# Weighting eight experts on ScalarE and summing y on TensorE in a recurrent attention and expert block

### Which function is being tuned?

```python
xn = _layernorm(x, axis=-1)
# attention: 16 heads of 8, q1, k1, q2, k2 rotated
s1 = jnp.einsum('bqhd,bkhd->bhqk', q1, k1)
s2 = jnp.einsum('bqhd,bkhd->bhqk', q2, k2)
pattern = jnp.where(causal[None, None], s1 / D * (s2 / D), 0.0)
y = jnp.einsum('bhqk,bkhd->bqhd', pattern, v).reshape(B, T, C)
s = y @ Wout.T
# experts: softmax gate, the two largest, their weights normalised
x_experts = jnp.einsum('btd,edm->btem', xn, We)
x_sel = jnp.take_along_axis(x_experts, top_idx[..., None], axis=2)
f = jnp.sum(x_sel * top_w[..., None], axis=2)
x = x + s * silu(f)
```

### Which lines change?

ScalarE weights all eight experts instead of four; the first four are weighted at the end of its step, behind the copy of yT. wF is laid out with the expert innermost, so that ScalarE writes with a stride of eight elements and VectorE's sum over experts reads without a stride. VectorE no longer forms y. TensorE transposes the eight slices of qZ, each with a stride of eight elements, and accumulates them in PSUM. qZ gets a second buffer.

```diff
-        qZ = sb("qZ", [P, H * ZF])
-        y = sb("y", [P, C])
+        qZ = two("qZ", [P, H * ZF])
-        wF = sb("wF", [P, E, C])
+        wF = sb("wF", [P, C, E])
...
-            def transpose_y(at):
-                pe.wait_ge(y_ready, at(1))
-                pe.transpose(p_y[:, 0:P], y[:, :], ident).then_inc(y_mm, 1)
+            def transpose_y(at, c):
+                for half in range(2):
+                    pe.wait_ge(qZ_ready[half], at(1))
+                terms = qZ[c % 2][:, :].rearrange("p (hd i) -> p i hd", i=D)
+                for i in range(D):
+                    mm = pe.matmul(p_y[:, 0:P], terms[:, i, :], ident, start=(i == 0), stop=(i == D - 1),
+                                   is_transpose=True)
+                mm.then_inc(y_mm, 1)
...
-            def weigh(at, first):
-                act.wait_ge(wgt_ok, at(1))
-                act.wait_ge(f_mm[1], at(1))
-                if not first:
-                    act.wait_ge(f_ready, at(0))
-                for e in range(EB):
-                    mul = nc.scalar.activation(wF[:, EB + e, :], p_f[1][:, e * C:(e + 1) * C], ACT.Copy,
-                                               scale=wgt[:, EB + e:EB + e + 1])
-                mul.then_inc(wF_ready[1], 1)
+            def weigh(at, half, first=False):
+                if half == 0:
+                    act.wait_ge(wgt_ok, at(1))
+                    if not first:
+                        act.wait_ge(f_ready, at(0))
+                act.wait_ge(f_mm[half], at(1))
+                for e in range(half * EB, (half + 1) * EB):
+                    mul = nc.scalar.activation(wF[:, :, e], p_f[half][:, (e - half * EB) * C:(e - half * EB + 1) * C],
+                                               ACT.Copy, scale=wgt[:, e:e + 1])
+                mul.then_inc(wF_ready[half], 1)
...
             def step(at, c, first, last):      # ScalarE
-                weigh(at, first)
+                weigh(at, 1)
...
                 nc.scalar.mul(yT[:, :], p_y[:, 0:P], 0.5 / (D * D)).then_inc(yT_ready, 1)
                 if in_first(at) and c < NW:
                     copy_w_hi(c)
+                if not last:
+                    weigh(after(at, 1), 0)
...
-            def weigh(at):                      # VectorE
-                dve.wait_ge(wgt_ok, at(1))
-                dve.wait_ge(f_mm[0], at(1))
-                nc.vector.tensor_tensor(wF[:, 0:EB, :], p_f[0][:, :].rearrange("p (e m) -> p e m", e=EB),
-                                        wgt[:, 0:EB].unsqueeze(2).to_broadcast([P, EB, C]),
-                                        ALU.mult).then_inc(wF_ready[0], 1)
...
-                nc.vector.tensor_reduce(f[c % 2][:, :], wF[:, :, :].rearrange("p e m -> p m e"), AX.X,
+                nc.vector.tensor_reduce(f[c % 2][:, :], wF[:, :, :], AX.X,
                                         ALU.add).then_inc(f_ready, 1)
...
                 dve.wait_ge(z_mm[half], at(1))
+                if half == 0 and not is_peeled(at, 0, 2):
+                    dve.wait_ge(y_mm, at(-1))
...
-            def sum_y(at, first):
-                for half in range(2):
-                    dve.wait_ge(qZ_ready[half], at(1))
-                if not first:
-                    dve.wait_ge(y_mm, at(0))
-                nc.vector.tensor_reduce(y[:, :].rearrange("p (h d) -> p h d", h=H),
-                                        qZ[:, :].rearrange("p (h d i) -> p h d i", h=H, i=D), AX.X,
-                                        ALU.add).then_inc(y_ready, 1)
```

More of the change, by code:

```diff
@@ L166, in attention_moe_kernel @@
         state_ready = sem("state_ready")
-        y_ready, f_ready, g_ready = sem("y_ready"), sem("f_ready"), sem("g_ready")
+        f_ready, g_ready = sem("f_ready"), sem("g_ready")
         f_tanh_ok = sem("f_tanh_ok")
@@ L492, in step @@
                     scores(nxt, m, 1)
-                transpose_y(at)
+                transpose_y(at, c)
                 if last:
@@ L595, in _ @@
             mask_state(now, 0, True)
+            weigh(now, 0, True)
             def step(at, c, first, last):
@@ L858, in times_q1 @@
                 dve.wait_ge(z_mm[half], at(1))
+                if half == 0 and not is_peeled(at, 0, 2):
+                    dve.wait_ge(y_mm, at(-1))
                 q1 = rot[c % 2][:, half * HB * D:(half + 1) * HB * D].rearrange("p (s i) -> p s i", i=D)
                 nc.vector.tensor_tensor(
-                    qZ[:, half * BANK:(half + 1) * BANK].rearrange("p (s d i) -> p s d i", d=D, i=D),
+                    qZ[c % 2][:, half * BANK:(half + 1) * BANK].rearrange("p (s d i) -> p s d i", d=D, i=D),
                     p_z[half][:, :].rearrange("p (s d i) -> p s d i", d=D, i=D),
@@ L910, in _ @@
             moments(after(now, 2))
-            weigh(now)
             dve.wait_ge(stats_ok, 3)
@@ L966, in step @@
                 times_q1(at, c, 1)
-                sum_y(at, first)
                 if in_first(at) and c < NW:
@@ L975, in step @@
                 if not last:
-                    weigh(nxt)
                     mask_scores(nxt, m)
```

### What did one profiled run look like?

How to read it: one execution, slowest core, us unless ns; L and a number is a source line. 1 busy time by engine, 2 the same in 40 slices (tenths; PEclk the granted TensorE clock), 3 DMA queues, 4 the chain that set the end, 5 groups by cost and what they waited for, 6 DMA issues and landing times. The chain is left out here.

```text
span 347.3 us, 11112 instructions
## 1 busy us (share of the span) xinstructions
PE 309.8 (89%) x4008; PEld 183.9 (53%) x4008; DVE 316.4 (91%) x831; ACT 167.1 (48%) x676; POOL 230.8 (66%) x373
## 2 busy tenths in 40 slices
PE   5997999989998899889999899898998899988983
PEld 2342655555655555555655455555655455655542
DVE  1769799899998999989998999989999999999993
ACT  2344355455444544555545455445545545554540
POOL 2456488667765776667767677767866677667642
PEclk9998799999999999999999999999999999999997
DMA  7700000000000000000000000000000000000000
GB/s 193 171 2 4 8 2 10 9 10 8 10 10 0 8 8 8 8 8 8 0 8 8 8 8 8 8 0 8 8 8 8 8 8 6 1 9 9 9 9 15
DMA packets 11442, 5.50 MB, mean 16 GB/s; under 512 B 1440, under 2 KB 11424, under 8 KB 11424
## 3 DMA queue, kind: packets, MB, share of 16 engines
q1 hardware_dynamic: 10592, 5.06, 5.5%
q10 hardware_dynamic: 832, 0.20, 0.3%
HBM read 3.16 MB, written 2.10 MB: 15 GB/s over the span
## 5 line engine op out<-in xcount | busy, mean ns | idle before, releaser
L384 PE MATMUL bank<-kv,s2m 64*64 64x64 f32 x2048 | 74.3, 223 | 0.0
L384 PEld LDWEIGHTS bank<-kv,s2m 64*64 64x64 f32 x2048 | 65.5, 136 | 16.6 <-issue 12.8
L640 POOL TENSOR_TENSOR kv<-rot,vl 128x1024 f32<-128x1024 f32 x32 | 62.4, 1951 | 2.5
L830 DVE TENSOR_REDUCE f<-wF 128x128 f32<-128x1024 f32 x32 | 61.8, 1930 | 0.0
L370 PE MATMUL bank<-q2Th,k2T 32*64 32x256 f32 x512 | 52.5, 398 | 3.4 <-ACT q2Th L578 0.3
L632 POOL TENSOR_TENSOR rot<-trig 128x128 f32<-128x128 f32 x64 | 29.1, 454 | 35.6 <-DVE trig L766 35.6
L860 DVE TENSOR_TENSOR qZ<-bank,rot 128x512 f32<-128x512 f32 x64 | 43.9, 686 | 8.6 <-PE bank L412 8.0
L695 POOL TENSOR_TENSOR rstd<-vare,cst 128x1 f32<-128x1 f32 x32 | 20.9, 652 | 39.2 <-DVE vare L745 39.2
L766 DVE TENSOR_TENSOR trig<-bank,cst 128x512 f32<-128x512 f32 x64 | 40.9, 679 | 4.0 <-PE bank L285 3.6
L850 DVE TENSOR_TENSOR s2m<-bank,cst 128x512 f32<-128x512 f32 x64 | 40.9, 680 | 1.9 <-PE bank L370 1.9
L555 ACT ACTIVATE dS<-bank,cst 128x128 f32<-128x128 f32 (+1 forms) x128 | 34.8, 355 | 15.3 <-PE bank L346 14.6
(11 more groups left out here) (78 smaller groups left out, 562.2 us busy)
## 6 DMA issues: line engine op xcount, KB each, us to landing
x_sb<-in_L_attn_x SPq DMA_DIRECT2D x8, 256.0 KB, 5.4
out<-res SPq DMA_DIRECT2D x32, 64.0 KB, 1.5
w_e<-in_L_ffn_We SPq DMA_DIRECT2D x1, 512.0 KB, 4.9
cst<-shape_consts SPq DMA_DIRECT2D x1, 134.5 KB, 2.3
w_raw<-in_L_attn_Wq SPq DMA_DIRECT2D x2, 64.0 KB, 3.3
w_raw<-in_L_attn_Wk ACTq DMA_DIRECT2D x1, 64.0 KB, 2.4
w_raw<-in_L_attn_Wv ACTq DMA_DIRECT2D x1, 64.0 KB, 3.3
w_raw<-in_L_attn_Wout ACTq DMA_DIRECT2D x2, 32.0 KB, 3.3
```

What stands on the lines that cost most here:

```text
L384: mm = pe.matmul(p_z[half][rows, slot * ZF:(slot + 1) * ZF], s2m[p][rows, half * HB + slot, :], kv[p][rows, h * ZF:(h + 1) * ZF], start=(s ...
L640: nc.gpsimd.tensor_tensor(kv[p][:, :].rearrange("p (h d i) -> p h d i", h=H, d=D), k1.unsqueeze(2).to_broadcast([P, H, D, D]), v.unsqueeze ...
L830: nc.vector.tensor_reduce(f[c % 2][:, :], wF[:, :, :].rearrange("p e m -> p m e"), AX.X, ALU.add).then_inc(f_ready, 1)
```

### What were the times without the change?

| what | value |
|---|---|
| the profiled execution's own time | 349.16 us |
| its span in the profile | 347.3 us |
| TensorE busy | 309.8 us (89%) |
| TensorE weight loads (overlapped) | 183.9 us (53%) |
| VectorE busy | 316.4 us (91%) |
| ScalarE busy | 167.1 us (48%) |
| GpSimd busy | 230.8 us (66%) |
| VectorE, sum over experts (line 830) | 32 of 1930 ns |
| VectorE, sum over i to y (line 872) | 32 of 1220 ns |
| VectorE, weighting of four experts (line 822) | 680 ns a chunk |
| ScalarE, weighting of one expert (line 541) | 128 of 377 ns |

### What did the forecast say?

With VectorE relieved, TensorE's order of work was taken to bound the kernel: 0.75 + 0.36 - 0.6 - 0.1 = 0.4 us a chunk, some 13 us over 31 chunks, with a little for the stride 364 us, between 349 and 379.

### Faster or slower?

New time over old: 1.0513, so slower.

The changed kernel takes 366.67 us (median of four runs, 365.86 to 367.34) against 349.4 us for the kernel before (median of four), timed beside it: a ratio of 1.0513, 95% interval 1.0483 to 1.0542. It is slower by 17.3 us. The span of the profiled execution goes from 347.3 to 364.3 us.

What follows compares the result with a forecast made beforehand.

Steps and rivals of the forecast that it cites:

- A new wait for the weighting: TensorE's first expert half waits for ScalarE's weighting behind the yT copy: about 0.5 us in three chunks of four.
- Seven more transposes, 0.75 us a chunk: On TensorE behind the scores, seven added transposes following each other at 0.10 us add 0.75 us a chunk.
- 0.6 us of waiting for y: TensorE's wait for VectorE's y sum, 18.6 us in all, goes: 0.6 us a chunk gained.
- The small allowance for the stride: The transposes' operand, now with a stride of eight elements, may cost more; a little allowed, no size given.
- The wait for the gated tile goes, 0.1 us a chunk: TensorE's wait for the gated tile, 3.5 us in all, should go too: 0.1 us a chunk gained.
- The other side: Less VectorE work brings rotations, scores and masks forward: half a microsecond a chunk, about 345 us; faster given 0.17.

### Why was the prediction right, and where its terms were off?

The forecast was 364 us: per chunk 0.36 us for a new wait of TensorE and 0.75 for seven more transposes, less 0.6 and 0.1 for two waits that go. The kernel took 366.67 us.

The main cause of the 17.3 us is shown: TensorE's first expert half waits for ScalarE, which weights those experts only behind the copy of yT. With that one call moved ahead of the copy, and nothing else changed, the kernel took 341.1 us instead of 366.67, and the wait of 17.0 us was gone from the trace.

*A new wait for the weighting* was the step that carried the forecast, and it is what happened. Its end was well placed: 1.47 us after the end of the transposes forecast, 1.52 measured (203.41 to 204.93). Its cost was put at 0.36 us a chunk and is 0.79, the one term that was clearly mis-sized, for three reasons. First, TensorE would have come to the experts sooner than assumed: 0.98 us after the end of the transpose was read from a chunk in which TensorE had just restarted from its wait for y; with eight transposes in a row it is 0.77 (209.88 to 210.65, with the weighting moved ahead). Second, the late start is not all: the matmul behind the wait follows 0.34 us later instead of 0.23. Third, the forecast spared one chunk in four, because the loop's branch already left a gap there; but that gap lay ahead of the projection, not between it and the experts, and all four chunks of a turn show the same stretch of 2.57 to 2.60 us. Against an unbroken row this makes 0.86 us (1.52 - 0.77 + 0.11) in every chunk; the kernel before was not unbroken there either, with a stretch of 1.80 us against 1.71, which leaves about the 0.79.

So the idle rows of the profile understate such a wait: 0.56 us are shown as idle, and 0.83 us are lost from start to start. The Trainium skill, in "TensorE: Matmul & The Clock Gate", section "Step-by-step: what each phase is for", says that the drain of one matmul overlaps the fill of the next when they follow each other. The traces agree: matmuls with 512 columns last 0.39 to 0.40 us and start 0.23 to 0.24 us apart in an unbroken row, and 0.96 us apart across a wait that the profile counts as 0.56.

*Seven more transposes, 0.75 us a chunk*, against *0.6 us of waiting for y*: right in kind, even in fact. Seven at the 0.10 us that the forecast read are 0.70, not 0.75, but the eight take 0.99 us (202.25 to 203.24) where the one took 0.21 (205.09 to 205.30), 0.78 more. The stretch that holds them went only from 1.57 to 1.59 us, so what went, the wait for y and the gap at the loop's branch, was worth about 0.76 us a chunk. The small allowance for the stride fits in size: without the stride of the transposes that stretch takes 1.53 us, yet the kernel took 367.38 us, no less, since VectorE then writes with a stride instead. With the transposes alone put into the kernel before, it took 343.92 us against 348.4, so they are not the loss.

*The wait for the gated tile goes, 0.1 us a chunk*: right, 0.14 us shorter in the stretch that holds it.

*The other side*, that less VectorE work brings everything forward by half a microsecond a chunk, did not come: VectorE lost 57 us of busy time, and in the loop nothing but the two waits above became shorter. TensorE's order of work set the pace.

The sum of the forecast, 0.4 us a chunk, is 0.67 in the trace (42.95 against 40.27 us for a loop turn of four); the chunk of the kernel before took 10.07 us and not the 10.6 that the forecast names, which its sum does not use. That the time of 366.67 us came so near to 364 is in part luck. Over the last 28 chunks the loss was 19.3 us, and 2.3 us came back ahead of them, where the kernel before ran for 6.8 us at a granted clock of 0.50 and the changed kernel did not. The forecast did not have this.

### What carries over to other kernels?

When work is handed to an idle engine, what counts is where in that engine's order it is put: here the same change made the kernel 17.3 us slower with four of the weightings behind a copy that waits for TensorE, and 7.3 us faster with them ahead of it, some 3 us of that at the start of the kernel, where only the kernel before had a low clock. Look for the wait that the moved work releases, and ask what the receiving engine itself waits for just before it. Two parts of a change that live off the same idle time do not add: the transposes alone changed a chunk of the loop by -0.03 us, the weighting alone by +0.10, both together by +0.67. And look at the granted clock of both traces before a few microseconds are put down to the change.

### What did the runs show of the hardware that was not expected?

A few microseconds between runs of the kernel before go with TensorE's clock: of 13 runs the fastest, 346.7 us, had a mean granted clock of 0.993, and the slowest, 350.48 us, one of 0.975.

VectorE's small comparison with 8 elements, which took 226 ns (median) before, takes 724 ns in the changed kernel. In 23 of 32 chunks it starts there while GpSimd forms kv, and ends 0.02 to 0.03 us after it; in the others it takes at most 0.24 us. In the kernel before it mostly started in the last tenths of a microsecond of kv, or behind it. One such chunk of the changed kernel:

```profile
207.57 1.95 POOL L649 TENSOR_TENSOR kv<-rot,vl 128x1024 f32<-128x1024 f32 x1
```

```profile
208.21 0.69 DVE L864 TENSOR_TENSOR qZ<-bank,rot 128x512 f32<-128x512 f32 x1
208.82 0.73 DVE L794 TENSOR_SCALAR chosen_first<-cst,idx 128x8 f32<-128x8 f32 x1
```

GpSimd ends at 209.52, the comparison at 209.55, while the product into qZ, which reads one operand from PSUM, keeps its length beside the same GpSimd instruction. The Trainium skill, in "SBUF — State Buffer", section "SBUF: two separate sides", says that a GpSimd instruction and a VectorE instruction that runs in a mode with two ports, or has two inputs in SBUF while GpSimd reads SBUF, exclude each other: the first to start holds the shared ports for the whole instruction. These rows agree in that the comparison ends with kv; which of the two conditions it meets, with one tensor and one scalar for each partition, is not shown. TensorE's list of waits has none for it.

A stride of eight elements lengthens one ScalarE write from 377 to 511 ns, but four in a row only from 1.15 us to 1.26: most of the added time overlaps with the next instruction.
